# Attention mix of a four-layer kernel: the shift's transposes and the copy of the output, each moved later in its step

## The chip, the cores and the metric

The kernel runs on one core of a Trainium2 chip. The core has five engines with an instruction stream each: TensorE (PE) for matmuls and transposes, VectorE (DVE), ScalarE (ACT), GpSimd (POOL) and SyncE (SP), which here only issues DMAs. They meet through semaphores. The metric is the device time of one execution in microseconds (us), lower is better.

## The reference

The input is 16 sequences of 512 tokens with 256 features. Four residual layers follow, each on the layer-normed x:

```
x = x + attention(layernorm(x), Wq, Wk, Wv, Wo)     # 16 heads of 16, rotary, softmax
x = x + mixture(layernorm(x))                       # 64 experts, 8 per token, and a shared one
x = x + forget_attention(layernorm(x))              # a gated linear recurrence
x = x + mixture(layernorm(x))                       # the same weights again
```

The change lies in the first layer. What it computes for each sequence and head:

```
scores = einsum('bhqd,bhkd->bhqk', q, k) / sqrt(16)
attn = softmax(scores, axis=-1)
out = einsum('bhqk,bhkd->bhqd', attn, v)
out = out.transpose(0, 2, 1, 3).reshape(B, S, D)
return out @ Wo.T
```

## The kernel before, in words

The first layer has two stages. The first one makes queries, keys and values. The second one, `attention_mix` (L340), is the place of the change. It works on one pair of heads at a time: 16 sequences with 8 pairs each are 128 steps. Head 0 of a pair lies in rows 0 to 63 of the queries and keys, head 1 in rows 64 to 127.

The softmax needs the maximum of each row of the scores before the exponentials. So the products of queries and keys are computed twice. In its first pass a pair takes eight products of 128 queries by 512 keys (`max_products`, L603, L612), and VectorE takes the row maximum of each (`maxima`, L708). After four pairs, one quarter, the maxima are ready for all of them. GpSimd splits them into a high and a low fp16 part by three small operations (`split`, L551 to L556). TensorE transposes the result (`turn_shift`, L616, L623) and VectorE copies it to `m_parts` (`copy_shift`, L718). Four small DMAs, two from SP (L490) and two from GpSimd (L566), write these rows into the queries as additional rows. The second pass (`scores`, L626, L638) then gives scores with the maximum taken off, transposed, and ScalarE takes the exponentials (`exponentials`, L768). The first scores of a quarter wait for these DMAs (L632, L633).

`mix_values` (L642, L653) multiplies the exponentials with the values, for a group of four heads (two pairs) in one bank `ps_o`. A group takes four calls, t = 0 to 3. ScalarE copies the sum to `o_sb` (`copy_output`, L771, L777). The call with t = 0 of the next group waits for that copy (L648). `turn_output` (L658, L666) transposes the copy two steps later and VectorE divides by the sum of the exponentials (`normalise`, L726, L731). Once in a sequence the result is transposed (`turn_att`, L679), copied by ScalarE (L784), multiplied with Wo (`project`, L692), and x is added (`residual`, L742).

Every engine walks through all steps and in each through a list of stages in a written order (`walk_pairs`, L459). A stage carries a lag: stage with lag 5 works in step s on pair s - 5. So a step of TensorE is: products, scores, mix, (shift), products, scores, (output), products, scores, mix, products, scores, and at times the attention's transpose or the projection. The shift has lag 1 and occurs in every fourth step, an even one. The output's copy and transposes occur in odd steps.

PSUM has eight banks here. Four, `ps_m`, hold the products for the maxima and are also used by the shift, the output and the projection. Three, `ps_s`, hold scores and the attention's transposes. One is `ps_o`. The banks of `ps_m` and `ps_s` are given out in turn by `M_ORDER` and `S_ORDER` (L373, L375), which say in which order the stages of a step take one. A stage waits until the user of its bank four (or three) turns earlier has been read. All engines read from these lists which bank is theirs.

Of the kernel before, what the change touches and what calls it, by code (L numbers as in the profile page):

```python
# [339 lines left out]
def attention_mix(nc, dram, x_in, x_out, const):  # L340
# [8 lines left out]
    PAIRS = H // 2  # L349
# [8 lines left out]
    L_TURN, L_S, L_MIX, L_OCOPY, L_OTURN = 1, 5, 7, 8, 10  # L358
    L_ATT, L_OUT, L_STORE = (10, 12), (11, 13), 14
# [3 lines left out]
    def turns_in_order(order, total):  # L363
        at, n = {}, 0
        for s in range(total):
            for name, lag, every, phase in order:
# [3 lines left out]
        return at  # L370

    M_RING, S_RING = 4, 3
    M_ORDER = ([(f"max{i}", 0, 1, 0) for i in range(2)] + [("shift", L_TURN, 4, 3)] + [(f"max{i}", 0, 1, 0) for i in range(2, 4)]  # L373
               + [("output", L_OTURN, 2, 1)] + [(f"max{i}", 0, 1, 0) for i in range(4, 8)] + [(f"out{q}", L_OUT[q], PAIRS, PAIRS - 1) for q in range(2)])
    S_ORDER = [(f"score{i}", L_S, 1, 0) for i in range(8)] + [(f"att{q}", L_ATT[q], PAIRS, PAIRS - 1) for q in range(2)]  # L375
    M_AT, S_AT = turns_in_order(M_ORDER, TOTAL + 16), turns_in_order(S_ORDER, TOTAL + 16)
    M_PERIOD, S_PERIOD = 2 * (8 * PAIRS + 2 + PAIRS // 2 + 2), 2 * (8 * PAIRS + 2)
# [1 line left out]
    with ExitStack() as ctx:  # L379
# [79 lines left out]
        def walk_pairs(eng, stages, unrolled=1):  # L459
            deepest = max(lag for lag, _ in stages)  # L460

            def step(base, k, peeled):
                for lag, stage in stages:
                    if peeled and not 0 <= PERIOD * base + k - lag < TOTAL:
                        continue
                    stage(Pair(base, k - lag), Pair(base, k))

            for base in range(unrolled):
                for k in range(PERIOD):
                    step(base, k, True)  # L470
            with eng.Fori(unrolled, TOTAL // PERIOD) as base:
                for k in range(PERIOD):
                    step(base, k, False)
            for k in range(deepest):
                step(TOTAL // PERIOD, k, True)
# [121 lines left out]
        def _(pe):  # L597
# [85 lines left out]
            def project(q):  # L683
                def stage(n, step):
# [5 lines left out]
                    for t in range(2):  # L690
                        for c in range(2):
# [1 line left out]
                    last.then_inc(m_filled, 1)  # L693
                return stage

            walk_pairs(pe, [(0, max_products(0)), (L_S, scores(0)), (L_MIX + 1, mix_values(1)), (L_TURN, turn_shift), (0, max_products(1)), (L_S, scores(1)),
                            (L_OTURN, turn_output),
                            (0, max_products(2)), (L_S, scores(2)), (L_MIX, mix_values(0)), (0, max_products(3)), (L_S, scores(3)),
                            (L_ATT[0], turn_att(0)), (L_ATT[1], turn_att(1)), (L_OUT[0], project(0)), (L_OUT[1], project(1))])

# [1 line left out]
        def _(dve):  # L702
# [30 lines left out]
            def residual(q):  # L733
                def stage(n, step):
# [3 lines left out]
                    if q == 0:  # L738
# [3 lines left out]
                    nc.vector.tensor_tensor(xo[:, q], out, xr[n.u][:, 2 * q:2 * q + 2, :], ALU.add).then_inc(m_drained, 1)  # L742
                return stage

            walk_pairs(dve, [(0, maxima(0)), (L_TURN, copy_shift), (0, maxima(1)), (L_OTURN, normalise), (0, maxima(2)), (0, maxima(3)),
                             (L_OUT[0], residual(0)), (L_OUT[1], residual(1))], unrolled=2)

        @block.scalar
        def _(act):
            act.wait_ge(w_turned, 1)  # L750
            nc.scalar.activation(woT[:], ps_s[0][:].rearrange("p (c a) -> p c a", c=2), ACT.Copy).then_inc(w_copied, 1)

            act.wait_ge(fill_set, 1)
            for k in range(2):
                act.wait_ge(const["parts_stored"][k], 16 * SEQS // 2)
            for e in range(2):
                at = slice(EDGE * e + FILL_ROW, EDGE * (e + 1))
                source = fill[at, :].rearrange("p (g t) -> p g t", g=1).to_broadcast([EDGE - FILL_ROW, PAIRS, S])
                nc.scalar.activation(ks[1][at, :, :], source, ACT.Copy).then_inc(rows_set, 1)

            def exponentials(i):
                def stage(n, step):
                    group, j, t = n.k // 2, 2 * (n.k % 2) + i % 2, i // 2
                    if j == 0:
                        wait(act, pv_done, n.count(2, t + 1 - 2 * QT))
                    name = f"score{i}"
                    act.wait_ge(s_filled, s_turn(name, step) + 1)
                    nc.scalar.activation(probs[:, group % 2, j, t, :], s_bank(name, step)[:], ACT.Exp, scale=DK ** -0.5).then_inc(s_drained, 1)  # L768
                return stage

            def copy_output(n, step):  # L771
                if n.p % 2 != 1:
                    return
                group = n.k // 2
                act.wait_ge(pv_done, n.count(2, 2))
                wait(act, m_filled, m_turn("output", n.ahead(L_OTURN - 4)) + 1)
                nc.scalar.activation(o_sb[:, group % 2, :], ps_o[:], ACT.Copy).then_inc(o_copied, 1)  # L777

            def copy_att(q):
                def stage(n, step):  # L780
                    if n.p != PAIRS - 1:
                        return
                    act.wait_ge(s_filled, s_turn(f"att{q}", step) + 1)
                    nc.scalar.activation(attT[:, q], s_bank(f"att{q}", step)[:].rearrange("p (a b) -> p a b", b=P), ACT.Copy).then_inc(s_drained, 1)  # L784
                return stage

            walk_pairs(act, [(L_S, exponentials(i)) for i in range(2)] + [(L_OCOPY, copy_output)]
                       + [(L_S, exponentials(i)) for i in range(2, 8)] + [(L_ATT[0], copy_att(0)), (L_ATT[1], copy_att(1))])


def moe_front(nc, tag, dram, x_in, x_out, const):
# [1361 lines left out]
```

## Time and profile before

| | |
|---|---|
| time, median of 3 runs | 2473.31 us (2471.53 to 2474.18) |
| time of the profiled execution | 2471.53 us |
| its span in the trace | 2469.9 us |
| attention mix, about | 230 us to 1030 us of the span |
| products for the maxima (L612) | 2 x 512 matmuls |
| maxima (L708) | 1024, 679 ns each |
| exponentials (L768) | 1024, 595 ns each |

The page puts the busy time of an engine as a share of the whole span, which holds four layers with different limits. For a change in one stage the stretch of that stage is to be read. In the timeline each row has its start, its duration, the engine, the line and what it writes and reads. A row can hold several instructions in succession (x4), and in brackets stands how long the engine was idle before, and who ended that. PE is the matmul itself, PEld the load of its weights, which runs ahead of it.

### The profile page before, as it was taken

To read this page: it belongs to the slowest core of one execution; us is meant where nothing else is said; L and a number is where in the kernel's file an instruction comes from. 1 tells how busy PE (TensorE), PEld (TensorE's weight loads), DVE (VectorE), ACT (ScalarE), POOL (GpSimd) and SP (SyncE) were. 2 spreads that over 40 slices of the span, in tenths; PEclk is the share of its full clock that TensorE was granted. 3 is DMA by queue.
4 is the path that set the end of the run, shared out by engine and by line. 5 is a ranking of instruction groups with operands and counts; after the bars stand their busy time and mean duration, and the time that the engine had idled before them with its cause. 6 is when DMAs were issued, how large, how long until landed. Compare 5 with 4: busy or idle time off the path is not lost. (4 is left out here: it accounts for less than half of the span.)

```text
span 2469.9 us, 48305 instructions
## 1 busy us (share of the span) xinstructions
PE 2255.2 (91%) x14822; PEld 1231.3 (50%) x14822; DVE 1688.1 (68%) x4310; ACT 1345.6 (54%) x2741; POOL 1138.5 (46%) x1495
## 2 busy tenths in 40 slices
PE   8997798999999999699989996999999969998997
PEld 5664122222222222266557663666666646655765
DVE  6777899999999998267643323777777757763322
ACT  5666677777777877555223233555555425433322
POOL 7986111111111111134247774877777724326776
PEclk9998799999999999989989998999999989998999
DMA  6654222122221221155949872111111026776886
GB/s 196 213 192 161 74 57 74 56 77 63 66 75 54 73 58 50 61 166 195 326 137 248 222 159 57 27 38 38 36 40 31 21 78 213 230 271 184 224 209 111
DMA packets 256150, 300.01 MB, mean 121 GB/s; under 512 B 24352, under 2 KB 241648, under 8 KB 255984
## 3 DMA queue, kind: packets, MB, share of 16 engines
q1 hardware_dynamic: 222208, 249.03, 32.4%
q0 software_dynamic: 29184, 46.43, 9.2%
q10 hardware_dynamic: 4592, 2.47, 0.4%
q8 instruction: 89, 1.46, 0.2%
q14 instruction: 77, 0.63, 0.1%
HBM read 192.13 MB, written 105.19 MB: 120 GB/s over the span
## 5 line engine op out<-in xcount | busy, mean ns | idle before, releaser
L768 ACT ACTIVATE a_probs<-a_ps_s 128x512 f32<-128x512 f32 x1024 | 554.2, 595 | 180.9 <-PE a_ps_s L638 178.6
L708 DVE TENSOR_REDUCE a_row_max<-a_ps_m 128x1 f32<-128x512 f32 x1024 | 630.6, 679 | 21.4 <-PE a_ps_m L612 16.2
L653 PE MATMUL a_ps_o<-a_probs,a_va 128*32 128x512 f32 x2048 | 274.4, 609 | 0.2 <-ACT a_o_sb L777 0.2
L1748 POOL TENSOR_TENSOR b_spread<-b_decay,held_own_sb 128x512 f32<-128x512 f32 x256 | 267.8, 1078 | 8.6 <-DVE b_weight L1809 8.6
L1809 DVE TENSOR_TENSOR b_weight<-b_ps_s,b_spread 128x512 f32<-128x512 f32 x256 | 163.8, 682 | 9.4 <-PE b_ps_s L1950 9.4
L551 POOL CAST a_high<-a_row_max 128x32 f16<-128x32 f32 x32 | 6.5, 204 | 296.1 <-DVE a_row_max L708 296.1
L590 POOL DMA_DIRECT2D x<-a_xo x32 | 24.2, 755 | 254.2 <-DVE a_row_max L708 216.8
L612 PE MATMUL a_ps_m<-first_ks,first_qs 48*128 48x512 f16 x512 | 106.8, 414 | 20.8 <-DVE a_row_max L708 15.3
L638 PE MATMUL a_ps_s<-first_qs,first_ks 50*128 50x512 f16 x512 | 101.7, 394 | 23.7 <-ACT a_probs L768 19.0
L1558 DVE SCALAR_TENSOR_TENSOR m2e_h<-m2e_act_g,m2e_xg,m2e_ps_h 128x192 f32<-128x192 f32 x64 | 26.5, 414 | 140.3 <-ACT m2e_act_g L1487 140.3
L322 PE MATMUL a_ps_qk<-a_w_qk,a_xnT 128*128 128x512 f32 x256 | 122.2, 600 | 0.0
L1558 DVE SCALAR_TENSOR_TENSOR m1e_h<-m1e_act_g,m1e_xg,m1e_ps_h 128x192 f32<-128x192 f32 x64 | 26.5, 414 | 139.2 <-ACT m1e_act_g L1487 139.2
L638 PE MATMUL a_ps_s<-second 50*128 50x512 f16 x512 | 98.4, 381 | 20.8 <-ACT a_probs L768 18.1
L612 PE MATMUL a_ps_m<-second 48*128 48x512 f16 x512 | 100.5, 389 | 9.4 <-DVE a_row_max L708 4.5
L1886 ACT ACTIVATE b_o_sb<-b_ps_o,held_b_den_eps 128x512 f32<-128x512 f32 x64 | 44.0, 688 | 111.4 <-PE b_ps_o L1960 111.4
L612 PEld LDWEIGHTS a_ps_m<-first_ks,first_qs 48*128 48x128 f16 x512 | 24.9, 94 | 154.8 <-DVE a_row_max L708 101.1
L612 PEld LDWEIGHTS a_ps_m<-second 48*128 48x128 f16 x512 | 24.7, 93 | 149.8 <-DVE a_row_max L708 98.0
L1212 PE MATMUL m1f_ps_h<-m_kept,held_ws_gate_up_sb 128*128 128x512 f32 x192 | 96.3, 635 | 0.0
L202 POOL TENSOR_TENSOR a_qk<-a_rot_cos,a_rot_sin 128x512 f32<-128x512 f32 x64 | 81.0, 1266 | 24.1 <-DVE a_rot_sin L238 23.4
L1212 PE MATMUL m2f_ps_h<-m_kept,held_ws_gate_up_sb 128*128 128x512 f32 x192 | 92.1, 611 | 0.0
L1826 DVE TENSOR_TENSOR b_xo<-b_ps_w,b_xt 128x256 f32<-128x256 f32 x63 | 26.8, 425 | 93.4 <-PE b_ps_w L1985 93.4
L653 PEld LDWEIGHTS a_ps_o<-a_probs,a_va 128*32 128x32 f32 x2048 | 40.9, 108 | 68.3 <-issue 67.9
(397 smaller groups left out, 5362.7 us busy)
## 6 DMA issues: line engine op xcount, KB each, us to landing
parts<-second SPq DMA_DIRECT2D x16, 1536.0 KB, 6.3
rows<-m_early SPq DMA_DIRECT2D x32, 640.0 KB, 3.7
m_early<-x SPq DMA_DIRECT2D x31, 512.0 KB, 4.3
second<-parts SPq DMA_DIRECT2D x192, 64.0 KB, 2.6
m_own<-in_L_ffn_w_gate_dram SPq DMA_DIRECT2D x24, 384.0 KB, 4.2
m_own<-in_L_ffn_w_up_dram SPq DMA_DIRECT2D x24, 384.0 KB, 5.2
m_early<-in_L_ffn_w_gate_dram SPq DMA_DIRECT2D x24, 384.0 KB, 4.5
m_early<-in_L_ffn_w_up_dram SPq DMA_DIRECT2D x24, 384.0 KB, 5.2
```

Source lines behind the costliest of these rows:

```text
L202: nc.gpsimd.tensor_tensor(qk[:, u, :], rot_cos[:, u, :], rot_sin[:, u, :], ALU.add).then_inc(qk_done, 1)
L322: last = nc.tensor.matmul(ps_qk[u][:], xnT[:, u, c, :], w_qk[:, c, :], start=c == 0, stop=c == 1)
L612: nc.tensor.matmul(m_bank(names[e], step)[:], qs[u][rows, n.p, t * P:(t + 1) * P], ks[u][rows, n.p, :], start=True, stop=True).then_inc(m_ ...
L638: nc.tensor.matmul(s_bank(names[e], step)[:], ks[u][rows, n.p, t * P:(t + 1) * P], qs[u][rows, n.p, :], start=True, stop=True).then_inc(s_ ...
L653: last = nc.tensor.matmul(ps_o[VW * j:VW * (j + 1), :], va[n.u][:, t, (h0 + j) * VW:(h0 + j + 1) * VW], probs[:, group % 2, j, t, :], star ...
L708: nc.vector.tensor_reduce(row_max[:, n.k // 4 % 2, t, e, n.p % 4:n.p % 4 + 1], m_bank(name, step)[:], AX.X, ALU.max).then_inc(m_drained, 1)
L768: nc.scalar.activation(probs[:, group % 2, j, t, :], s_bank(name, step)[:], ACT.Exp, scale=DK ** -0.5).then_inc(s_drained, 1)
L1212: last = nc.tensor.matmul(ps_h[i][:], w_gu[:, c, i, :], x_turned[:, kept_at(r), c, :], start=c == 0, stop=c == 1)
L1558: nc.vector.scalar_tensor_tensor(h[:, i % 2, j, :], act_g[:, i % 2, j, :], xg[:, i % XB, j, D + e:D + e + 1], ps_h[j][:, 1, :], ALU.mult, ...
L1748: nc.gpsimd.tensor_tensor(spread[:, n % 2, heads].rearrange("p h t c -> p (h t) c"), decay[:, n % 3, heads].rearrange("p h (t o) -> p (h t ...
L1809: nc.vector.tensor_tensor(weight[:, n % 2, heads, :], ps_s[r][:].rearrange("p h (j t) -> p (h j) t", t=P), spread[:, n % 2, heads].rearran ...
L1886: nc.scalar.activation(o_sb[:, n % 2, :], ps_o[:].rearrange("p i a -> p (i a)"), ACT.Identity, bias=den_eps[:]).then_inc(o_copied, 1)
```

## The change

Two stages are moved within a step. The shift (its transposes on TensorE, the copy on VectorE, and its turn in `M_ORDER`) goes from behind the first pair of products to behind the second; the output keeps its place among the products, and where the two stand side by side in the lists the output's turn now comes first in `M_ORDER` and on VectorE. They never occur in the same step. ScalarE's copy of the output goes from behind the first two exponentials of a step to behind the first four. No instruction is added or removed, and the lists of SP and GpSimd stay.

```diff
-    M_ORDER = ([(f"max{i}", 0, 1, 0) for i in range(2)] + [("shift", L_TURN, 4, 3)] + [(f"max{i}", 0, 1, 0) for i in range(2, 4)]
-               + [("output", L_OTURN, 2, 1)] + [(f"max{i}", 0, 1, 0) for i in range(4, 8)] + [(f"out{q}", L_OUT[q], PAIRS, PAIRS - 1) for q in range(2)])
+    M_ORDER = ([(f"max{i}", 0, 1, 0) for i in range(4)] + [("output", L_OTURN, 2, 1), ("shift", L_TURN, 4, 3)]
+               + [(f"max{i}", 0, 1, 0) for i in range(4, 8)] + [(f"out{q}", L_OUT[q], PAIRS, PAIRS - 1) for q in range(2)])
...
-            walk_pairs(pe, [(0, max_products(0)), (L_S, scores(0)), (L_MIX + 1, mix_values(1)), (L_TURN, turn_shift), (0, max_products(1)), (L_S, scores(1)),
-                            (L_OTURN, turn_output),
+            walk_pairs(pe, [(0, max_products(0)), (L_S, scores(0)), (L_MIX + 1, mix_values(1)), (0, max_products(1)), (L_S, scores(1)),
+                            (L_TURN, turn_shift), (L_OTURN, turn_output),
                             (0, max_products(2)), (L_S, scores(2)), (L_MIX, mix_values(0)), (0, max_products(3)), (L_S, scores(3)),
...
-            walk_pairs(dve, [(0, maxima(0)), (L_TURN, copy_shift), (0, maxima(1)), (L_OTURN, normalise), (0, maxima(2)), (0, maxima(3)),
+            walk_pairs(dve, [(0, maxima(0)), (0, maxima(1)), (L_OTURN, normalise), (L_TURN, copy_shift), (0, maxima(2)), (0, maxima(3)),
...
-            walk_pairs(act, [(L_S, exponentials(i)) for i in range(2)] + [(L_OCOPY, copy_output)]
-                       + [(L_S, exponentials(i)) for i in range(2, 8)] + [(L_ATT[0], copy_att(0)), (L_ATT[1], copy_att(1))])
+            walk_pairs(act, [(L_S, exponentials(i)) for i in range(4)] + [(L_OCOPY, copy_output)]
+                       + [(L_S, exponentials(i)) for i in range(4, 8)] + [(L_ATT[0], copy_att(0)), (L_ATT[1], copy_att(1))])
```

On TensorE, in a step with the shift in the middle of the stage (L612 products, L638 scores, L653 mix, L623 the shift's transposes):

```order
 L653 MATMUL a_ps_o<-a_probs,a_va 32x512 x4
+L14 REGISTER_ALU
+L612 MATMUL a_ps_m<-first_ks,first_qs 128x512 x2
+L14 REGISTER_ALU
+L638 MATMUL a_ps_s<-second 128x512 x2
 L619 REGISTER_ALU
 L14 REGISTER_ALU
 L623 MATMUL a_ps_m<-held_ident_sb,a_high_low 16x128 x4
-L14 REGISTER_ALU
-L612 MATMUL a_ps_m<-first_ks,first_qs 128x512 x2
-L14 REGISTER_ALU
-L638 MATMUL a_ps_s<-second 128x512 x2
```

A pair of products and a pair of scores that followed the transposes now stand ahead of them.

On VectorE, in a step with the shift that is followed by the projection (L708 maxima, L718 the copy, L742 the residual):

```order
 L731 TENSOR_TENSOR a_att<-a_ps_m,a_rden 128x4x64
-L708 TENSOR_REDUCE a_row_max<-a_ps_m 128x1 x6
+L708 TENSOR_REDUCE a_row_max<-a_ps_m 128x1 x8
 L718 CAST a_m_parts<-a_ps_m 16x512
-L708 TENSOR_REDUCE a_row_max<-a_ps_m 128x1 x6
+L708 TENSOR_REDUCE a_row_max<-a_ps_m 128x1 x4
 L742 TENSOR_TENSOR a_xo<-a_ps_m,a_xr 128x512
 L708 TENSOR_REDUCE a_row_max<-a_ps_m 128x1 x4
```

Two maxima more stand ahead of the copy, and two fewer behind it.

On ScalarE, at the start of the stage (L768 exponentials, L777 the output's copy):

```order
 L751 ACTIVATE a_woT<-a_ps_s 128x512
 L759 ACTIVATE second<-a_fill 32x4096 x2
-L768 ACTIVATE a_probs<-a_ps_s 128x512 x34
+L768 ACTIVATE a_probs<-a_ps_s 128x512 x36
 L777 ACTIVATE a_o_sb<-a_ps_o 128x512
 L768 ACTIVATE a_probs<-a_ps_s 128x512 x16
```

The exponentials of four steps and two more, 34, stood ahead of the first copy. Now it is four steps and four more.

## Rows read from the trace of the kernel before

**Rows 1.** The page, its span and the busy time of each engine

```profile
span 2469.9 us, 48305 instructions
...
PE 2255.2 (91%) x14822; PEld 1231.3 (50%) x14822; DVE 1688.1 (68%) x4310; ACT 1345.6 (54%) x2741; POOL 1138.5 (46%) x1495
```

**Rows 2.** Stretch, length, busy PE, PEld, DVE, ACT, POOL (instructions), clock, DMA share, GB/s

```profile
703.08:750.94 47.86, 43.79 (x306) 13.18 (x304) 43.79 (x77) 37.56 (x70) 6.35 (x16) 1.00 0.24 66
```

**Rows 3.** Timeline of an odd step: start, duration, engine, line, [idle before]

```profile
709.23 0.39 PE L612 MATMUL a_ps_m<-first_ks,first_qs 48*128 48x512 f16 x2
...
709.46 0.38 PE L638 MATMUL a_ps_s<-second 50*128 50x512 f16 x2
709.87 2.16 ACT L768 ACTIVATE a_probs<-a_ps_s 128x512 f32<-128x512 f32 x4 [0.45 <-PE a_ps_s L638]
...
710.52 0.39 PE L638 MATMUL a_ps_s<-second 50*128 50x512 f16 x2
...
712.06 0.60 ACT L777 ACTIVATE a_o_sb<-a_ps_o 128x512 f32<-128x512 f32 x1
712.07 0.38 PE L638 MATMUL a_ps_s<-second 50*128 50x512 f16 x2
...
712.38 0.66 PE L666 MATMUL a_ps_m<-held_ident_sb,a_o_sb 128*128 128x128 f32 x4
712.55 2.19 ACT L768 ACTIVATE a_probs<-a_ps_s 128x512 f32<-128x512 f32 x4
...
713.55 1.07 PE L653 MATMUL a_ps_o<-a_probs,a_va 128*32 128x512 f32 x8
...
714.77 0.38 PE L638 MATMUL a_ps_s<-second 50*128 50x512 f16 x2
...
715.19 1.08 ACT L768 ACTIVATE a_probs<-a_ps_s 128x512 f32<-128x512 f32 x2 [0.45 <-PE a_ps_s L638]
```

**Rows 4.** Timeline of the step with the shift ahead of it

```profile
702.39 3.67 DVE L708 TENSOR_REDUCE a_row_max<-a_ps_m 128x1 f32<-128x512 f32 x6
...
703.08 0.38 PE L638 MATMUL a_ps_s<-second 50*128 50x512 f16 x2
...
705.04 0.20 POOL L551 CAST a_high<-a_row_max 128x32 f16<-128x32 f32 x1 [12.45 <-DVE a_row_max L708]
...
706.09 0.60 PE L623 MATMUL a_ps_m<-held_ident_sb,a_high_low 128*16 128x128 f32 x4 [0.56 <-DVE a_row_max L708]
...
706.89 0.68 DVE L718 CAST a_m_parts<-a_ps_m 16x512 f16<-16x512 f32 x1 [0.82 <-PE a_ps_m L623]
```

**Rows 5.** Groups by line, 500 to 1000 us; then the answer on L777

```profile
L718 DVE CAST a_m_parts<-a_ps_m 16x512 f16<-16x512 f32 x21 | 14.3, 679 | 16.5 <-PE a_ps_m L623 16.5
...
L777 ACT ACTIVATE a_o_sb<-a_ps_o x64: 597/598/604, 283.8 to 1028.5; 128x512 f32<-128x512 f32 x64
```

**Rows 6.** An early shift, one that the DMA holds, and the landing of L566

```profile
278.00 0.68 DVE L718 CAST a_m_parts<-a_ps_m 16x512 f16<-16x512 f32 x1 [2.06 <-PE a_ps_m L623]
...
996.14 0.68 DVE L718 CAST a_m_parts<-a_ps_m 16x512 f16<-16x512 f32 x1 [1.78 <-PE a_ps_m L623]
...
999.89 0.39 PE L638 MATMUL a_ps_s<-second 50*128 50x512 f16 x2 [1.07 <-DMA second<-a_m_parts]
...
DMA to landing us min/median/max: 1.6/1.6/2.8
```

**Rows 7.** Timeline of two steps with the projection ahead

```profile
724.48 0.38 PE L638 MATMUL a_ps_s<-second 50*128 50x512 f16 x2
...
726.10 1.06 PE L653 MATMUL a_ps_o<-a_probs,a_va 128*32 128x512 f32 x8
...
727.32 0.38 PE L638 MATMUL a_ps_s<-second 50*128 50x512 f16 x2
...
733.70 0.38 PE L638 MATMUL a_ps_s<-second 50*128 50x512 f16 x2
...
736.16 0.38 PE L638 MATMUL a_ps_s<-first_qs,first_ks 50*128 50x512 f16 x2
```

## The prediction

> **What bounds the kernel now.** I started with the page's first part. TensorE is busy 91% of a span of 2469.9 us, VectorE 68% [rows 1]. The change touches one stage only, the attention mix, so the busy shares of the whole span say little. The row of the stretches shows one full round of that stage, eight steps, from 703.08 to 750.94: 47.86 us, in which TensorE is busy 43.79, VectorE 43.79, ScalarE 37.56, at a granted clock of 1.00, which is 2.4 GHz [rows 2]. 128 steps are 16 such rounds. Two engines are equally full, so the busy shares don't tell which one sets the pace. The timeline does.
>
> Take an ordinary odd step [rows 3]. The last scores of the step before start at 709.46 and ScalarE takes them at 709.87, 0.41 later. The three banks of scores let the next pair start only when the first of those exponentials is done: 710.52, 0.65 after its start. Then come four values of one mix and a pair of products, then the second pair of scores at 712.07, 1.55 after the first. The output's transposes and a third pair follow, the other mix starts at 713.55, and the last scores at 714.77, 1.22 later. The step is 5.31 us. Nowhere in this chain does TensorE's own row show a stop for VectorE. Where its weight loader is said to wait for VectorE, the matmuls of the mix are still streaming. VectorE's own work in such a step is eight maxima at 0.60 (six take 3.67 with the last one's 0.68, so (3.67 - 0.68) / 5) [rows 4] and some 0.6 of normalising, 5.4 us. So the loop of TensorE and ScalarE and the work of VectorE stand within 0.1 of each other in this step, and in a step without output VectorE needs only 8 x 0.60 = 4.8. I take the loop of TensorE and ScalarE as the bound, and VectorE as a bound only where it waits itself.
>
> The step where it waits is the one with the shift, every fourth. VectorE stops 16.5 us in 21 cases for the shift's transposes, 0.79 each [rows 5]. In the step from 703.08 TensorE first waits for GpSimd's three small operations: GpSimd starts at 705.04, the transposes at 706.09, VectorE's copy at 706.89 [rows 4]. TensorE stands in front of the transposes with both products and scores queued behind. The first scores after it come at 710.52, 7.44 after 703.08 [rows 3, 4].
>
> **The change, part by part.** The counts of instructions stay; three things move.
>
> *The shift, on TensorE and VectorE.* It now stands behind the second pair of scores, and on VectorE behind four maxima instead of two. Count from the last scores of the odd step before as 0. First scores 1.06 (0.41 + 0.65), second scores 1.06 + 1.55 = 2.61, transposes 0.31 later, as the output's stand behind their scores (712.07 to 712.38): 2.92. Is the shift ready? A pair of products stands some 0.22 ahead of its scores (709.23 and 709.46), so the seventh maximum starts at -0.22 + 0.41 = 0.19 (I take 0.41 for VectorE too) and the eighth at 0.79. In the trace that eighth one starts at 702.39 + 3 x 0.60 = 704.19, GpSimd 0.85 later and the transposes can go 1.05 after that [rows 4]: 0.79 + 1.90 = 2.69. So the transposes no longer wait. VectorE does its maxima 1 to 4 at 1.39, 1.99, 2.79 (their products come at 2.38), 3.39 and copies at 3.99, without a stop. The fifth and sixth products need the third maximum drained, 3.52; scores 3.74, mix 4.05, last scores 4.05 + 1.22 = 5.27. The step took from 703.08 to 709.46, 6.38. That is 1.1 won.
>
> *But the shift has a reader.* The copied rows go by DMA into the queries, two transfers from SP and two from GpSimd, and the first scores of the very next step wait for them, with every later matmul queued behind. The copy itself hardly moved: it stood 3.81 behind the last scores (703.08 to 706.89) and stands at 3.99 [rows 4]. What is the way from the copy's start to those scores? Three views bound it. In the round shown they start 3.63 behind the copy (706.89 to 710.52) and are not held by the DMA [rows 3, 4]. At 996.14 the copy starts and the scores are held until 999.89 by the DMA: 3.75. GpSimd's transfers land in 1.6 us in the median and in 2.8 at most, 1.2 later [rows 6]. So 3.7 in the usual case, 4.9 in a late one. Scores can start at 3.99 + 3.7 = 7.69. Without the DMA they would at 5.27 + 1.06 = 6.33. Before it was 7.44. So the step's gain of 1.1 is lost again in front of the next step, and 0.25 more. Bounds: -1.1 if the DMA didn't hold, +1.4 if it were always late. I take +0.25, since both ends of 3.63 to 3.75 are measured.
>
> The Trainium skill, "DMA: Bandwidth & Descriptors", section "Anatomy of one DMA — SWDGE (gpsimd) path", puts the fixed part of such a transfer at about 2.0 us whatever its size. The row says 1.6 in the median for 4 KB. By the page the landing would be 0.4 later and each of these waits too, some 6 us more over sixteen; by the row it isn't, and the row decides.
>
> Every second shift is followed by the projection. There the attention's transpose delays the first scores by one exponential, 0.49 (two take 1.08, and 1.08 - 0.60 is left for the distance) [rows 3]: the copy is at 4.48, the last scores at 5.76, and from last scores to the next first ones the projection makes it 2.46 (733.70 to 736.16): 8.22. The DMA asks for 4.48 + 3.7 = 8.18, so it is just hidden. Before, it was 8.84 (727.32 to 736.16) [rows 7]. That gives -0.62. If the DMA is late there, +0.6 instead.
>
> *ScalarE's copy of the output.* It moves behind exponentials 3 and 4 of an odd step. It now stands at 712.06, when the mix that it reads has just ended, and fills a gap of ScalarE: the third exponential starts at 712.55 behind it and would have had nothing to read before 712.07 + 0.41 = 712.48 [rows 3]. Who waits for the copy? The mix at 713.55, the first of the next group, since all groups share one bank. In the order of before the copy was done by 712.66, so the mix waited for nothing but its turn, 1.48 behind the second scores. Now: scores, 0.41, exponential 3, 0.49, exponential 4, 0.49, copy, and 0.65 until TensorE sees it (a copy takes 0.60 as an exponential does): 2.04. The mix starts 0.56 later, and the last products and scores stand behind it. In the odd step with the projection ahead the mix stood 1.62 behind the scores (724.48 to 726.10) [rows 7], so there it is 0.42. There are 64 copies [rows 5], four in a round: 3 x 0.56 + 0.42 = 2.10. It costs nothing only if VectorE sets the pace, which is the first rival; from above I bound it by a whole copy, 0.60 [rows 5], in each of the four, +2.4.
>
> *The turns of the product banks.* Four banks are given out in the written order, and shift and output never fall in one step. The pair behind the shift now needs the third maximum, 3.52, against 3.45 by turn: 0.07, and it is in the sum.
>
> **The sum.** A round: +2.10 for the copies, +0.25 for the shift with the DMA behind it, -0.62 for the other: +1.73. Sixteen rounds: +27.7. The first shifts come before scores are made; there VectorE alone waits, up to 2.06 [rows 6], and I give back 2. The profiled execution took 2471.53 by the clock of the runs, 1.6 above its span; with +25.7 it is 2497.2. The median of the three runs, 2473.31, is 1.8 above it: **2499**.
>
> **Rivals.**
>
> *VectorE sets the pace and the copy is free.* For it: VectorE is as busy as TensorE [rows 2], and its 0.79 for each of 32 shifts is gone, 25 us, to 2448. The point from which this decides is whether VectorE still has work in hand when the delayed mix ends. Against it: its products wait for that mix in any case, and it has slack of 47.86 - 43.79 = 4.1 in a round. Chance 0.10. This is the one that ends faster.
>
> *The DMA lands before it is needed.* Then the direct shift gives -1.1 instead of +0.25, the round is +0.4, and the time 2473.31 + 16 x 0.4 - 2, about 2477; halfway, with a landing of 3.2, 2488. For it: 3.63 was not held. Against it: 3.75 was, in the same stage. Chance of the whole 0.05, of half 0.08.
>
> *The DMA lands late in most rounds.* Landings of 2.8 appear in the row [rows 6]. SP's order isn't changed, but its large loads now start closer to the small ones. 16 x 1.2 more gives 2518; with the other shifts late also, 2538. Chance 0.13.
>
> *The two cancel,* with a copy that costs 0.3. Then the round is 1.2 - 0.37 = +0.8, 2484. Chance 0.06; a round at zero 0.04.
>
> **Chances and range.** The forecast itself has 0.54. A change under 0.2%, 5 us, can't be told from none. Faster 0.10 from the first rival. Same 0.09 from the whole of the second and the zero round. Slower 0.81. The range leaves out the first rival below and the worst of the late landings above, and takes in the rest from half an early landing: 2480 to 2522.
>
> **What would show it.** In the changed trace: the wait of VectorE for the shift's transposes falls from 0.79 to under 0.1. A row appears that was nearly empty, matmuls of scores waiting for the DMA of the shifted rows, about 16 times with some 1.4 each. The mix stands some 2.0 behind the second scores in an odd step, with a wait for ScalarE's copy, and VectorE stops for products at the seventh maximum. A round is some 49.6 long instead of 47.86. I am wrong if that mix still starts 1.5 behind, or if a round is shorter than 47.9.

## The result, and the profile after

The changed kernel takes 2517.18 us (median of 4 runs, 2516.05 to 2518.51) against 2472.42 us for the kernel before on the same chip. The ratio is 1.0182, with a 95% interval of 1.0165 to 1.0200: it is slower by 45 us. The forecast was 2499, slower by 26 us, in a range of 2480 to 2522. The direction and the range held; the forecast had little more than half of the loss.

From the page of the changed kernel come its span, the busy time of the engines [rows 1] and three groups of section 5:

```profile
span 2535.8 us, 48305 instructions
...
PE 2269.8 (90%) x14822; PEld 1238.7 (49%) x14822; DVE 1696.1 (67%) x4310; ACT 1340.0 (53%) x2741; POOL 1138.4 (45%) x1495
...
L708 DVE TENSOR_REDUCE a_row_max<-a_ps_m 128x1 f32<-128x512 f32 x1024 | 640.7, 681 | 78.0 <-PE a_ps_m L612 67.7
L768 ACT ACTIVATE a_probs<-a_ps_s 128x512 f32<-128x512 f32 x1024 | 556.3, 598 | 234.8 <-PE a_ps_s L638 232.1
L653 PE MATMUL a_ps_o<-a_probs,a_va 128*32 128x512 f32 x2048 | 281.6, 624 | 29.3 <-ACT a_o_sb L777 28.7
```

The profiled execution is 19 us and more above the other runs of this kernel (2537.58 us), so its span is not compared with that of before. In the stage itself the last residual (L742) starts at 1082.8 against 1037.1 in the trace of before, 45.7 later, about as much as the medians differ. The other 20 us lie behind the stage, in code that wasn't changed: 1453 us there against 1433. The last group shows a wait that was 0.2 us on the page of before: the mix waits 28.7 us for ScalarE's copy of the output.

The groups by line from 500 to 1000 us show what answers to [rows 5]. VectorE stopped 16.5 us for the shift's transposes and now 0.0. TensorE stops 18.4 for the copy, and 6.5 in this group alone for the DMA of the shifted rows:

```profile
L653 PE MATMUL a_ps_o<-a_probs,a_va 128*32 128x512 f32 x1272 | 173.0, 616 | 18.4 <-ACT a_o_sb L777 18.4
...
L638 PE MATMUL a_ps_s<-second 50*128 50x512 f16 x320 | 62.8, 389 | 20.5 <-ACT a_probs L768 14.0 <-DMA second<-a_m_parts 6.5
...
L718 DVE CAST a_m_parts<-a_ps_m 16x512 f16<-16x512 f32 x20 | 13.4, 668 | 0.0
```

Now one odd step, behind the projection, in the timeline. It answers to [rows 3] and, with the projection, to [rows 7]:

```profile
701.30 0.38 PE L638 MATMUL a_ps_s<-first_qs,first_ks 50*128 50x512 f16 x2
...
709.57 0.38 PE L638 MATMUL a_ps_s<-second 50*128 50x512 f16 x2
...
711.11 0.38 PE L638 MATMUL a_ps_s<-second 50*128 50x512 f16 x2
...
711.52 1.08 ACT L768 ACTIVATE a_probs<-a_ps_s 128x512 f32<-128x512 f32 x2 [0.45 <-PE a_ps_s L638]
...
712.49 0.61 ACT L777 ACTIVATE a_o_sb<-a_ps_o 128x512 f32<-128x512 f32 x1
...
713.15 1.07 PE L653 MATMUL a_ps_o<-a_probs,a_va 128*32 128x512 f32 x8 [0.49 <-ACT a_o_sb L777]
...
714.37 0.38 PE L638 MATMUL a_ps_s<-second 50*128 50x512 f16 x2
...
714.57 9.12 DVE L708 TENSOR_REDUCE a_row_max<-a_ps_m 128x1 f32<-128x512 f32 x14 [0.16 <-PE a_ps_m L612]
```

The second scores start at 711.11, two exponentials follow, the copy starts at 712.49, and the mix at 713.15, held by the copy. That is 2.04 behind the scores, where it was 1.48 to 1.62. The forecast said 2.04. At 714.57 VectorE has been idle for 0.16 before its seventh maximum. From the last scores at 701.30 to the first ones behind the projection at 709.57 it is 8.27, forecast 8.22, before 8.84.

The step with the shift and the one behind it, for [rows 4]:

```profile
725.55 0.38 PE L638 MATMUL a_ps_s<-second 50*128 50x512 f16 x2
...
728.16 0.38 PE L638 MATMUL a_ps_s<-second 50*128 50x512 f16 x2
...
728.47 0.60 PE L623 MATMUL a_ps_m<-held_ident_sb,a_high_low 128*16 128x128 f32 x4
...
729.56 0.67 DVE L718 CAST a_m_parts<-a_ps_m 16x512 f16<-16x512 f32 x1
...
733.17 0.39 PE L638 MATMUL a_ps_s<-second 50*128 50x512 f16 x2 [1.30 <-DMA second<-a_m_parts]
...
734.64 0.61 PE L612 MATMUL a_ps_m<-first_ks,first_qs 48*128 48x512 f16 x2
...
737.62 1.93 PE L653 MATMUL a_ps_o<-a_probs,a_va 128*32 128x512 f32 x8
...
741.33 0.39 PE L612 MATMUL a_ps_m<-first_ks,first_qs 48*128 48x512 f16 x2
```

The transposes start at 728.47, 0.31 behind their scores, without a wait. VectorE copies at 729.56, 4.01 behind the last scores of the step before (forecast 3.99). The next first scores start at 733.17, held for 1.30 by the DMA, 3.61 behind the copy (forecast 3.7). So the shift's wait is gone and a wait for its transfers stands in its place. The rows at 734.64 and 737.62 show what the forecast didn't have: a pair of products takes 0.61 instead of 0.39 and a mix 1.93 instead of 1.07. At 741.33 a pair takes 0.39 again. In between, the granted clock (the third number from the end) is at half, 1.2 GHz:

```profile
735.00:741.00 6.00, 6.00 (x27) 1.73 (x24) 4.04 (x8) 3.11 (x6) 0.00 (x0) 0.50 0.56 133
```

Read in half microseconds, the trace has 27 us at that clock between 300 and 1000 us, in seven spells, and the trace of before 3. Each begins within about 1 us of the end of a stop for the DMA. Nine of the sixteen such stops have none behind them.

The length of a round is read from the copy of the shift, every second one:

```profile
606.38 0.67 DVE L718 CAST a_m_parts<-a_ps_m 16x512 f16<-16x512 f32 x1
...
656.04 0.67 DVE L718 CAST a_m_parts<-a_ps_m 16x512 f16<-16x512 f32 x1
...
705.80 0.67 DVE L718 CAST a_m_parts<-a_ps_m 16x512 f16<-16x512 f32 x1
...
757.61 0.67 DVE L718 CAST a_m_parts<-a_ps_m 16x512 f16<-16x512 f32 x1
```

The first two rounds here are 49.66 and 49.76 (forecast 49.6, before 47.86 [rows 2]); the third, which holds the slow stretch above, is 51.81. Of the 15 such rounds of the stage seven are under 50, and the other eight 50.6 to 53.7. Six of these eight hold a spell at the lower clock and nothing else out of the ordinary: five take 50.6 to 51.2, and the one above, with the longest spell, 51.8. In the other two (53.7, with the seventh spell, and 51.0) scores are held for 1.65 to 2.52 us, since the rows landed late.

### The profile page after: what moved, and what is told of

Same layout as the page of the kernel before. It is cut to its first block and busy times, and to the rows that moved or that the text cites. A ratio compares the mean times of both kernels' runs of the same rounds, so it can differ in the third digit from the quotient of the medians.

```text
span 2535.8 us, 48305 instructions
## 1 busy us (share of the span) xinstructions
PE 2269.8 (90%) x14822; PEld 1238.7 (49%) x14822; DVE 1696.1 (67%) x4310; ACT 1340.0 (53%) x2741; POOL 1138.4 (45%) x1495
## 5 line engine op out<-in xcount | busy, mean ns | idle before, releaser
L708 DVE TENSOR_REDUCE a_row_max<-a_ps_m 128x1 f32<-128x512 f32 x1024 | 640.7, 681 | 78.0 <-PE a_ps_m L612 67.7
L768 ACT ACTIVATE a_probs<-a_ps_s 128x512 f32<-128x512 f32 x1024 | 556.3, 598 | 234.8 <-PE a_ps_s L638 232.1
L653 PE MATMUL a_ps_o<-a_probs,a_va 128*32 128x512 f32 x2048 | 281.6, 624 | 29.3 <-ACT a_o_sb L777 28.7
L638 PE MATMUL a_ps_s<-first_qs,first_ks 50*128 50x512 f16 x512 | 102.4, 396 | 42.1 <-ACT a_probs L768 25.4
L638 PE MATMUL a_ps_s<-second 50*128 50x512 f16 x512 | 102.0, 395 | 38.1 <-ACT a_probs L768 24.3
L612 PE MATMUL a_ps_m<-first_ks,first_qs 48*128 48x512 f16 x512 | 107.9, 419 | 13.4 <-DVE a_row_max L708 12.0
L612 PE MATMUL a_ps_m<-second 48*128 48x512 f16 x512 | 100.9, 391 | 2.4 <-DVE a_row_max L708 1.9
L612 PEld LDWEIGHTS a_ps_m<-first_ks,first_qs 48*128 48x128 f16 x512 | 24.9, 94 | 149.3 <-DVE a_row_max L708 119.0
L653 PEld LDWEIGHTS a_ps_o<-a_probs,a_va 128*32 128x32 f32 x2048 | 41.4, 109 | 109.0 <-issue 67.6
L612 PEld LDWEIGHTS a_ps_m<-second 48*128 48x128 f16 x512 | 24.7, 93 | 143.0 <-DVE a_row_max L708 118.6
```

Source lines behind the costliest of these rows:

```text
L612: nc.tensor.matmul(m_bank(names[e], step)[:], qs[u][rows, n.p, t * P:(t + 1) * P], ks[u][rows, n.p, :], start=True, stop=True).then_inc(m_ ...
L638: nc.tensor.matmul(s_bank(names[e], step)[:], ks[u][rows, n.p, t * P:(t + 1) * P], qs[u][rows, n.p, :], start=True, stop=True).then_inc(s_ ...
L653: last = nc.tensor.matmul(ps_o[VW * j:VW * (j + 1), :], va[n.u][:, t, (h0 + j) * VW:(h0 + j + 1) * VW], probs[:, group % 2, j, t, :], star ...
L708: nc.vector.tensor_reduce(row_max[:, n.k // 4 % 2, t, e, n.p % 4:n.p % 4 + 1], m_bank(name, step)[:], AX.X, ALU.max).then_inc(m_drained, 1)
```

## The experiments

All have three or four rounds of timing against the kernel before. The time of before varied between the chips by some microseconds, so the ratio counts.

**Only the shift moved.** ScalarE's list is as before:

```diff
-            walk_pairs(act, [(L_S, exponentials(i)) for i in range(4)] + [(L_OCOPY, copy_output)]
-                       + [(L_S, exponentials(i)) for i in range(4, 8)] + ...
+            walk_pairs(act, [(L_S, exponentials(i)) for i in range(2)] + [(L_OCOPY, copy_output)]
+                       + [(L_S, exponentials(i)) for i in range(2, 8)] + ...
```

> The shift is moved as in the change; ScalarE's copy of the output stays behind two exponentials. Theory A (the terms of the prediction): the copies' +2.10 a round is gone, the two shift terms stay, -0.37 a round and -2 at the start, so about 2464 us; up to 2475 if the wait of the scores for the DMA also costs granted clock in the stretches that follow it. The mix starts 1.5 behind the second scores again. Theory B (the move of the shift is what costs, through the wait of the scores for the DMA, and the copy is nearly free): about 2510 us.

Measured: 2472.01 against 2470.17, ratio 1.0008 (0.9995 to 1.0021), no difference. Undisturbed rounds, those at full clock and without a late landing, are 47.5, 0.3 less than before (47.92 and 47.72 in turn, 47.8 in the mean), as the terms +0.25 and -0.62 say. But the scores wait 16 times for the DMA, from the waits between 300 and 1000 us:

```profile
PE a_ps_s L638 <- DMA first_qs<-a_m_parts: 11.8, 8, 2.6
PE a_ps_s L638 <- DMA second<-a_m_parts: 11.5, 8, 2.4
```

and there are rounds of 49 to 52, in stretches with a lower granted clock:

```profile
400.00:500.00 100.00, 90.88 (x612) 27.07 (x608) 87.51 (x153) 75.11 (x141) 12.55 (x32) 0.95 0.27 64
500.00:600.00 100.00, 91.96 (x644) 28.23 (x637) 92.25 (x161) 79.20 (x148) 14.34 (x37) 1.00 0.26 64
```

So theory B falls: the move of the shift costs nothing that shows in the time, and it gains nothing either.

**Only the copy moved.** The reverse of that edit, on the kernel before.

> Only the copy of the output moves behind four exponentials; the shift stays where it was. Theory A: +2.10 a round, 2472 + 34 = 2506 us, VectorE still stops about 0.8 for each shift, nearly no scores wait for the DMA, and the granted clock stays at 1.00 as before. Theory B: within 5 us of 2472, since VectorE hides the later mix.

Measured: 2498.96, ratio 1.0119 (1.0095 to 1.0144), 29 us; theory A said 34. Its undisturbed round is 49.66, +1.84 (forecast +2.10). Its waits from 300 to 1000 us:

```profile
PE a_ps_o L653 <- ACT a_o_sb L777: 27.8, 55, 0.7
...
DVE a_m_parts L718 <- PE a_ps_m L623: 23.4, 29, 1.0
...
PE a_ps_s L638 <- DMA first_qs<-a_m_parts: 2.7, 2, 1.4
```

Here 55 mixes wait for the copy, VectorE still stops 0.8 for each shift, and the scores wait twice for the DMA. The granted clock is 1.00 in all seven stretches of 100 us from 300 to 1000. Theory A holds. The copy makes two thirds of the loss by itself.

**The wait for the DMA taken away.** The changed kernel; from the third sequence on the transfers still run, but beside the rows that the scores read. GpSimd's pair is changed as SP's is, and TensorE and GpSimd have the steps of four sequences written out ahead of their loop instead of two, which no other kernel here has:

```diff
-                        pe.wait_ge(m_even_loaded[f], n.base * 64 + n.k // PAIRS * 32 + 32)
-                        pe.wait_ge(m_odd_loaded[f], n.base * 64 + n.k // PAIRS * 32 + 32)
+                        if isinstance(n.base, int) and PERIOD * n.base + n.k < PERIOD:
+                            pe.wait_ge(m_even_loaded[f], n.base * 64 + n.k // PAIRS * 32 + 32)
+                            pe.wait_ge(m_odd_loaded[f], n.base * 64 + n.k // PAIRS * 32 + 32)
...
-                    sp.dma_start(qs[u][row:row + 1, f * 4:(f + 1) * 4, :], m_parts[at:at + 4, f, :]) ...
+                    to = qs[u][row:row + 1, ...] if isinstance(seq.base, int) and seq.base == 0 else qs[u][row + 2:row + 3, ...]
+                    sp.dma_start(to, m_parts[at:at + 4, f, :]) ...
```

> The changed kernel, but from the third sequence on the shifted rows are written by the same DMAs beside the rows that the scores read, and the scores don't wait for them (the maxima of the first two sequences are then used for all). So only the wait of the scores for the DMA is taken away. Theory A: a round falls from 49.7 to about 48.4, and what late landings and lost clock cost goes too: 2474 to 2486 us. Theory C (the copy alone makes the whole difference, the scores would be late anyway): 2510 to 2517 us.

Measured: 2477.48, ratio 1.0029 (1.0018 to 1.0041). Two rows, a round apart:

```profile
592.92 0.67 DVE L724 CAST a_m_parts<-a_ps_m 16x512 f16<-16x512 f32 x1
...
641.34 0.67 DVE L724 CAST a_m_parts<-a_ps_m 16x512 f16<-16x512 f32 x1
```

The rounds are 48.4 to 48.5 from the fourth to the fifteenth, and the clock is 1.00 in every stretch from 300 to 1000 us. The forecast's rival without a wait for the DMA stood at 2477. So that wait and all that hangs on it cost 0.0153 of the time, 38 us. The 1.2 by which each round is shorter make 19 of them.

**Work for TensorE in that wait.** Five matmuls without use, in the changed kernel, ahead of the first scores of the quarters that no projection follows:

```diff
+                    if n.p == 4 and t == 0:
+                        wait(pe, s_drained, s_turn("score1", step) + 1 - S_RING)
+                        for _ in range(5):
+                            nc.tensor.matmul(s_bank("score0", step)[:], ks[u][0:PART_ROWS, n.p, 0:P], qs[u][0:PART_ROWS, n.p, :], start=True, stop=True)
```

> The changed kernel with five matmuls without use (48 x 128 by 48 x 512, fp16) on TensorE where it would wait for the DMA of the shifted rows, in the 16 quarters that no projection follows. They take 5 x 0.22 = 1.1 us of a wait of 1.3. Theory A (the part of the loss beyond the forecast is granted clock, lost because TensorE stands idle there): the granted clock of the stretches from 300 to 1000 us is 1.00 nearly everywhere, and the time falls by 8 to 15 us, to 2502 to 2509. Theory D (the clock has another reason, or costs nothing): 2515 to 2522 us and a clock of 0.95 to 0.98 as in the changed kernel.

Measured: 2507.95, ratio 1.0145 (1.0120 to 1.0171), 9 us less than the changed kernel, whose interval (1.0165 to 1.0200) just touches this one. The stage is shorter by as much in the traces: from the first copy of the shift to the last residual 820.5 us against 831.2. Three stretches, to be held against the changed kernel's:

```profile
600.00:700.00 100.00, 89.45 (x624) 27.72 (x623) 89.40 (x154) 75.06 (x142) 12.69 (x32) 1.00 0.24 64
700.00:800.00 100.00, 89.19 (x623) 27.45 (x621) 89.39 (x154) 75.05 (x142) 12.89 (x33) 1.00 0.25 64
800.00:900.00 100.00, 89.44 (x628) 27.51 (x626) 89.40 (x154) 75.06 (x143) 13.14 (x34) 1.00 0.24 64
```

```profile
600.00:700.00 100.00, 86.58 (x610) 26.54 (x608) 89.23 (x155) 74.94 (x143) 12.70 (x32) 1.00 0.25 65
700.00:800.00 100.00, 88.36 (x592) 26.66 (x596) 86.14 (x148) 72.05 (x137) 11.93 (x31) 0.95 0.24 61
800.00:900.00 100.00, 87.90 (x603) 26.56 (x596) 88.20 (x152) 74.34 (x140) 12.69 (x32) 0.97 0.26 64
```

The clock is 1.00 in the first block and falls to 0.95 in the second. Rounds are 49.5 to 49.8 from the fifth to the fourteenth. TensorE does more and the kernel is faster. Theory A holds for this kernel, within what the overlap of the intervals allows.

**The copy behind three exponentials,** on the kernel before: `range(3)` and `range(3, 8)` in ScalarE's list.

> The kernel before, with ScalarE's copy of the output behind three exponentials instead of two (the change put it behind four); the shift stays. Theory A (the copy costs only when its chain from the second scores, 0.41 + 0.49 for each exponential ahead of it + 0.65, is longer than TensorE's own 1.48 to the mix): one exponential ahead gives 1.55, 0.07 more in three of four odd steps, so +2 to +5 us and hardly any wait of the mix for the copy. Theory B (every place that the copy moves back costs alike): half of the 29 us of the kernel with the copy alone moved, +14 us.

Measured: 2470.49, ratio 1.0006 (0.9992 to 1.0021). Its waits:

```profile
DVE a_m_parts L718 <- PE a_ps_m L623: 22.9, 30, 1.8
...
PE a_ps_o L653 <- ACT a_o_sb L777: 1.4, 8, 0.2
```

Eight mixes wait for the copy instead of 55, 0.2 at most. An undisturbed round is 48.07 and 47.86 in turn, 0.15 longer, which over sixteen is the 2 us at the low end of theory A and can't be told from none in the time. Two exponentials back cost 29 us. So it isn't the place that costs but the chain from the second scores, once it is longer than TensorE's own way. Theory A.

**One DMA of two rows in each queue.** An attempt to shorten the way from the copy to the scores, on three kernels:

```diff
-                for r in range(2):
-                    row, at = PART_ROWS + r, r * 4
-                    sp.dma_start(qs[u][row:row + 1, f * 4:(f + 1) * 4, :], m_parts[at:at + 4, f, :]).then_inc(m_even_loaded[f], 16)
+                sp.dma_start(qs[u][PART_ROWS:PART_ROWS + 2, f * 4:(f + 1) * 4, :], m_parts[0:8, f, :]).then_inc(m_even_loaded[f], 16)
```

The same for GpSimd's pair, and the waits count 16 for a quarter instead of 32.

> The changed kernel with the shifted rows written by one DMA of two rows from each queue instead of two DMAs of one row; nothing else. Theory A: the way from the copy to the first scores falls by one issue of GpSimd, 0.54, from 3.61 to about 3.1, in the 16 quarters where the scores wait: -9 us, and some of the lost clock comes back, so 2500 to 2508 us. Theory E (the wait is set by the landing under load and not by the issues): 2513 to 2520.

> The shift moved alone, with one DMA of two rows from each queue. Theory A: the 47.5 of an undisturbed round falls by 0.5 to 47.0, and the clock is lost less often: 2452 to 2463 us, faster than the kernel before. Theory E: as with the shift alone, 2468 to 2475.

> The kernel before with one DMA of two rows from each queue. Theory A: its scores are ready for the DMA just as it lands, so nothing is won in ordinary rounds and only the few late landings get shorter: 2466 to 2471 us, within 0.2% of before. Theory F (fewer DMAs are worth something by themselves): 2460 or less.

Measured: 2577.43 (ratio 1.0461, 1.0433 to 1.0489) for the changed kernel, 2546.32 (1.0303, 1.0258 to 1.0348) with the shift alone moved, 2521.92 (1.0224, 1.0188 to 1.0259) for the kernel before. All theories missed, by 50 us and more, and in the other direction. The last of the three, one quarter in the timeline and the landing of GpSimd's transfers:

```profile
688.07 0.68 DVE L715 CAST a_m_parts<-a_ps_m 16x512 f16<-16x512 f32 x1 [0.66 <-PE a_ps_m L620]
...
688.77 0.63 SPq L488 DMA_DIRECT2D first_qs<-a_m_parts  x1
...
689.46 0.57 POOL L563 DMA_DIRECT2D first_qs<-a_m_parts  x1 [2.16 <-DVE a_row_max L705]
...
689.60 0.40 SPq L510 DMA_DIRECT2D a_xr<-in_L_attn_a_x_dram  x1
...
693.10 0.39 PE L635 MATMUL a_ps_s<-first_qs,first_ks 50*128 50x512 f16 x2 [1.52 <-DMA first_qs<-a_m_parts]
```

```profile
DMA to landing us min/median/max: 2.0/3.4/4.6
```

The transfers land in 3.4 us instead of 1.6 [rows 6], and scores that had not waited are held for 1.52. One thing stands out in these rows: SP's only DMA is through at 689.40, and so its load of x, 512 KB, goes out at 689.60, 1.53 behind the copy, while GpSimd is still issuing. With two DMAs from SP it went out 1.9 to 2.2 behind it. So I looked where late landings had been without this edit. In four traces (before, after, the shift alone, the copy behind three exponentials) they occur, the first quarter of the stage aside, which has other loads beside it, only where the large load goes out 1.93 to 1.97 behind the copy, and not in all of these; where it is 2.09 or more, not once, in some 40 quarters whose scores start early enough to show it. By itself this shows no cause, since the quarters with 1.93 to 1.97 are also those near the two ends of the stage. The next experiment moves the load.

**The load of x out of the way.** The shift alone moved, one DMA of two rows, and SP loads x behind the next sequence's queries and keys:

```diff
                     load_qk(b + 1, 1 - u, 0)
                 if not first:
+                    load_x(before, b - 1, 1 - u, seq)
                     load_m(seq, u, 0)
...
-                wait(sp, m_drained, m_turn("out1", before.ahead(-1 + L_OUT[1])) + 1)
-                sp.dma_start(xr[u][:], x_rows(x_in, b)).then_inc(xr_loaded[u], 16)
```

> The shift moved alone and the rows written by one DMA of two rows from each queue, as in the kernel that took 2546 us; and SP's load of x (512 KB), which stood right behind its rows of the shift and is issued about 1.5 us after the copy there, moves behind the next sequence's queries and keys. Theory H (a large load that SP issues before GpSimd's small transfers are through delays their landing; with SP's one DMA it got ahead of them): in the 16 quarters without a projection the wait for the DMA falls from 2.7 to about 0.8, the other quarters keep theirs, and the time falls to 2462 to 2490 us. Theory I (a transfer of two rows lands late by itself): the waits and the time stay, 2530 to 2550 us.

Measured: 2491.21, just above the range of theory H, ratio 1.0087 (1.0062 to 1.0112), against 2546.32 with the load in its old place.

```profile
521.70 0.67 DVE L724 CAST a_m_parts<-a_ps_m 16x512 f16<-16x512 f32 x1
...
522.39 0.64 SPq L488 DMA_DIRECT2D second<-a_m_parts  x1
...
523.09 0.57 POOL L572 DMA_DIRECT2D second<-a_m_parts  x1 [2.62 <-DVE a_row_max L714]
...
525.16 0.39 PE L644 MATMUL a_ps_s<-second 50*128 50x512 f16 x2 [1.15 <-DMA second<-a_m_parts]
...
529.90 0.39 SPq L496 DMA_DIRECT2D a_xr<-in_L_attn_a_x_dram  x1
```

The scores stand 3.46 behind the copy (525.16 - 521.70) and wait 1.15; in the fourteen quarters of this kind without the load it is 1.1 to 1.6. The same wait was 2.7 to 3.0 in the middle of the stage with the load ahead, and more at its ends. Theory H: the large load delays them. The expectation said 0.8. GpSimd's transfers of two rows land in 2.3 us in the median where those of one row took 1.6; whether that is the size or the 64 KB loads of queries and keys that still stand beside them, no run tells apart. Two loads stayed where they were. The load of v stands beside the transfers of the quarters with a projection, and three of these sixteen have waits of 2.4 to 3.3. At the end of the stage no more queries and keys are to be loaded, so the last two loads of x still go out 1.4 behind the copy, and the waits beside them are 3.4 and 4.3.

**Three attempts at a faster kernel.** The five matmuls without use with only the shift moved; the same kernel with the mix ahead of the first scores in the 16 steps that wait; and that order on the kernel before:

```diff
-            walk_pairs(pe, [(0, max_products(0)), (L_S, scores(0)), (L_MIX + 1, mix_values(1)), ...
+            walk_pairs(pe, [(0, max_products(0)), (L_S, only(scores(0), False)), (L_MIX + 1, mix_values(1)), (L_S, only(scores(0), True)), ...
```

Here `only(stage, direct)` runs the stage where `(n.p == 4) == direct`, and the waiting steps are the ones with pair 4.

> The shift moved alone, with the five matmuls without use while TensorE waits for the DMA of the shifted rows. With the shift alone undisturbed rounds took 47.5 against 47.8 before, but other rounds took 49 to 51 at a granted clock below 1.00, and the sum was no gain. Theory A (lost clock ate the gain): clock 1.00 in the stretches from 300 to 1000, rounds of 47.5 throughout, 2460 to 2467 us. Theory D (late landings and not the clock ate it): 2470 to 2475 us, with long rounds left.

> The shift moved alone, and in the 16 steps whose first scores wait for the DMA without a projection ahead, TensorE does the mix ahead of those scores instead of behind them (one step in eight). Theory A (TensorE stands for 1.3 us in front of the first scores): the mix of 1.0 us fits into that wait, the second scores come 1.06 behind the first instead of 1.55, 0.5 a round, and TensorE isn't idle long enough to lose clock: rounds of 47.0, 2450 to 2462 us, faster than the kernel before. Theory G (ScalarE or VectorE bounds that step once TensorE is free): rounds of 47.5, 2463 to 2470.

> The kernel before with the mix ahead of the first scores in those 16 steps; the shift stays. Theory A: there the scores aren't held by the DMA, so they start later by part of the mix, some 0.3, and win 0.5 behind it: -0.2 a round at most, 2464 to 2470 us. Theory G: later scores leave ScalarE idle and nothing comes back, 2472 to 2478.

Measured: 2474.10 (ratio 1.0032, 1.0016 to 1.0048), 2471.64 (1.0024, 1.0006 to 1.0041) and 2473.12 (1.0038, 1.0023 to 1.0053), against 2466.72. None is faster. With the useless matmuls the clock is back and most rounds are 47.5:

```profile
400.00:500.00 100.00, 92.95 (x638) 28.93 (x631) 90.42 (x157) 77.35 (x144) 13.78 (x34) 1.00 0.24 65
500.00:600.00 100.00, 94.20 (x655) 28.68 (x654) 92.48 (x162) 79.16 (x148) 14.25 (x37) 1.00 0.30 75
```

and still there is no gain in the median, with single rounds of 53.0 and 49.7 at the ends of the stage. Here theory D was nearer. But this isn't settled. In the two traces the stage takes 796.5 us with the shift alone and 786.6 with the matmuls (784.4 before), 10 less, so in these two executions the clock did give time back. All behind the stage is the same code in every run here, and it took 1421 to 1453 us in the fourteen traces: differences of a few microseconds in the medians can come from there. With the mix first, the held scores wait 0.31 instead of 1.30:

```profile
710.96 0.39 PE L638 MATMUL a_ps_s<-second 50*128 50x512 f16 x2 [0.31 <-DMA second<-a_m_parts]
```

but a round is 47.3 to 47.4 and not 47.0: the 0.5 behind the second scores came to 0.14 a round, and the time is above the ranges of both theories. On the kernel before the same order made a round 0.6 longer (48.4), where the scores had not been waiting, and theory G had that time. The kernel before remains the fastest.

## Why the prediction was right, and which of its terms was too small

*Which engine sets the pace: right.* The loop of TensorE and ScalarE bounds an ordinary step. The rival with VectorE as the bound and a free copy is out by the kernel with the copy alone: +29 us.

*The copy: right in its mechanism and in its size.* Forecast 2.04 from scores to mix, measured 2.04 behind the projection. Forecast +2.10 a round; with the copy alone a round is +1.84. In its trace the four intervals between scores that hold the late mix are longer by 0.43 to 0.63, 2.2 together. But the interval with the shift's transposes shrank from 2.70 (704.14 to 706.84 in the trace of before) to 2.40 (721.31 to 723.71), and the one of the other shift from 2.22 to 2.08: TensorE comes later there and waits less for GpSimd's split. The kernel with one exponential shows the bend between free and full price.

*The shift: right, the gain as well as its loss.* Transposes at 2.92 behind the last scores (728.47 - 725.55), forecast 2.92; copy at 4.01; the next scores at 7.62, forecast 7.69, before 7.44. The other quarters 8.27, forecast 8.22. With the shift alone a round is -0.3, forecast -0.37. Together the two moves give +1.9 where their sum would be 1.5. The 0.4 is what the wait for the shift took in with the copy alone (0.30 and 0.14): with the shift moved that wait is gone and hides nothing.

*The sum over the stage: this is the step that failed.* It was sixteen rounds of +1.73 less 2 at the start, +25.7. Sixteen undisturbed rounds of +1.9 are 30, but the kernel lost 45. The term for everything outside an undisturbed round was put at -2 and measured about +15. Two things are in it. One is the granted clock, which the prediction read as 1.00 and carried over without asking what a new stop of 1.3 us would do to it; work for TensorE in that stop gave back 9 us. The other is late landings, which the prediction had as a rival of its own at 0.13 and with nothing in the forecast itself: the changed kernel has scores held for 1.65, 2.51, 2.52 and 3.27 us at 356.93, 381.85, 988.39 and 1038.87.

Estimates of their sizes, from the one trace of each kernel:

- The six rounds with a spell at the lower clock and without a late landing are 7.7 us over undisturbed ones, and the seventh spell makes some 1 more. That is near the 9 that the matmuls gave back.
- The four late landings are some 6 over what is usual at their places. Before had nearly 4 of its own (scores held 1.35, 1.39 and 1.07).
- Behind the last shift some 4 more are lost: 17 us at the lower clock fall into the stage there, where in the trace of before they come behind it.
- The first two rounds, where the forecast gave back 2, lose 1.4 on top.

What each makes in the median isn't settled: with only the shift moved, the same useless matmuls brought the clock back and no time in the median. What is shown is that both hang on the wait for the DMA, since without it the time is 2477.

*The landing: the row was the better number.* The Trainium skill, "DMA: Bandwidth & Descriptors", section "Anatomy of one DMA — SWDGE (gpsimd) path", gives a fixed part of about 2.0 us. In ordinary quarters the 1.6 of before held (scores 3.61 behind the copy). For transfers of two rows with the load of x away, 2.3 in the median was measured, near the Trainium skill's figure. The 3.4 beside a large load lies well above both.

## What to carry to other kernels

When a wait is removed by moving work later, follow the moved result to its next reader, DMA included; here a gain of 1.1 us in one step was lost again in front of the next, with 0.2 more. A copy that fills a gap of its engine is free until the chain through it is longer than the way of the engine that waits, and then it costs its full excess in every step. And a forecast built from one undisturbed period needs a term of its own for the disturbed ones: ask what each new stop does to TensorE's clock, and which transfers it puts side by side.

## What the runs showed of the hardware

- A stop of TensorE of 1.3 us in a stage where it was busy 87% of the time was at times followed by a spell at the lower of its two clocks, 1.2 GHz (a pair of products 0.61 instead of 0.39 us, granted clock 0.50), and at times not. The stretch from 600 to 700 us has two such stops and a clock of 1.00, the one from 700 to 800 has 0.95.
- Small transfers issued by GpSimd (4 KB each) landed in 1.6 us in the median, and in 2.8 to 3.0 at most. Beside a 512 KB load from SP that went out about 0.15 us behind the start of GpSimd's last issue (1.95 against 1.8 behind the copy) they were late at times, and with 0.3 between them never. The ones of 8 KB landed in 3.4 to 3.5 in the median with the load out at 1.5, while GpSimd was still issuing. With the shift alone moved, one DMA of two rows in each queue made the kernel slower by 78 us (2546 against 2468), and moving the load of x away in all but the last two sequences took 55 of them back.
